# Filling a pipeline: sums into two banks with a later copy, and an addition moved ahead of a Newton iteration

**Profile.** The page is one execution under the profiler, slowest core; times in us unless marked ns, Lnnn a source line. Parts: engine busy times, 40 slices in busy tenths (PEclk is TensorE's granted clock), DMA queues, the critical chain, the costliest instruction groups (busy, mean ns, idle before and its releaser), DMA issues.

```text
span 1592.5 us, 35244 instructions
## 1 busy us (share of the span) xinstructions
PE 1493.7 (94%) x9461; PEld 592.8 (37%) x9461; DVE 1364.9 (86%) x4535; ACT 1043.4 (66%) x1663; POOL 671.1 (42%) x2180
## 2 busy tenths in 40 slices
PE   5888847779999999999999999999999999999997
PEld 2333312324343333433343433343434343433332
DVE  2888870589999999999999999999999999999995
ACT  4777725657676766767676766676766676655554
POOL 1444520654444444444444444444444444444410
PEclk8999965979999999999999999999999999999999
DMA  5888845468888888898888888898888888766776
GB/s 148 263 278 276 272 150 151 125 167 248 249 251 249 246 248 246 245 256 249 248 248 246 254 240 249 247 254 243 255 241 242 252 255 234 223 199 198 203 197 193
DMA packets 165442, 367.67 MB, mean 231 GB/s; under 512 B 33552, under 2 KB 136320, under 8 KB 165248
## 3 DMA queue, kind: packets, MB, share of 16 engines
q1 hardware_dynamic: 164128, 364.63, 78.9%
q10 hardware_dynamic: 1120, 0.80, 0.2%
HBM read 284.11 MB, written 54.59 MB: 213 GB/s over the span
## 4 chain that ended last, share of the span: by engine, by line
PE 77%; DVE 6%; issue 5%; POOL 5%; DMA 3%; SPq 3%; ACT 1%; POOLq 0%; DVEq 0%; ACTq 0%
PE z L755 22%; PE bank L769 21%; PE bank L682 8%; PE bank L521 5%; PE bank L719 5%; PE bank L536 4%; PE bank L528 3%; DMA c_scratch<-stat 3%; PE bank L766 2%; PE z L521 2%; PE bank L738 1%; POOL rtz L1342 1%; POOL rtz L1343 1%; SPq L509 1%; POOL rtz L1341 1%
## 5 line engine op out<-in xcount | busy, mean ns | idle before, releaser
L915 ACT ACTIVATE z<-z,b1s 128x896 f32<-128x896 f32 x448 | 421.3, 977 | 99.6 <-PE z L755 99.4
L1188 DVE TENSOR_TENSOR hs<-z,cbc 128x896 f32<-128x896 f32 x448 | 466.0, 1082 | 15.2 <-issue 8.4
L755 PE MATMUL z<-u,w1s 64*128 64x448 f32 x1792 | 401.5, 565 | 6.5 <-DVE hs L1188 6.3
L769 PE MATMUL bank<-hs,w2s 128*64 128x448 f32 x1792 | 403.4, 551 | 0.0
L755 PEld LDWEIGHTS z<-u,w1s 64*128 64x128 f32 x1792 | 153.6, 186 | 196.2 <-issue 118.1
L1380 POOL COPY cs<-cs 112x192 bf16<-112x192 bf16 x112 | 38.8, 347 | 372.5 <-DVE cs L1268 372.5
L895 ACT ACTIVATE stat<-bank 128x448 f32<-128x448 f32 x109 | 59.2, 543 | 182.1 <-PE bank L521 182.1
L769 PEld LDWEIGHTS bank<-hs,w2s 128*64 128x64 f32 x1792 | 107.5, 135 | 154.2 <-issue 127.1
L1341 POOL TENSOR_TENSOR rtz<-rt 112x8 f32<-112x8 f32 x336 | 66.8, 199 | 212.9 <-DVE rt L1169 195.3
L682 PE MATMUL bank<-xs,cw_pass 128*64 128x448 bf16 x1344 | 151.3, 361 | 0.0
L1388 POOL TENSOR_TENSOR x1t<-yr,xin 128x448 f32<-128x448 f32 x112 | 127.4, 1138 | 42.9 <-POOL rt L1344 29.4
(11 more groups left out here) (150 smaller groups left out, 2582.3 us busy)
## 6 DMA issues: line engine op xcount, KB each, us to landing
cbc<-c_scratch SPq DMA_DIRECT2D x224, 448.0 KB, 4.8
cbc<-c_scratch SPq DMA_DIRECT2D x448, 224.0 KB, 5.8
xin<-in_x_dram SPq DMA_DIRECT2D x168, 224.0 KB, 6.0
xs<-sg SPq DMA_DIRECT2D x448, 58.0 KB, 3.7
vt<-v_scratch SPq DMA_DIRECT2D x112, 224.0 KB, 6.9
out_dram<-ob SPq DMA_DIRECT2D x112, 224.0 KB, 5.7
v_scratch<-x1t SPq DMA_DIRECT2D x77, 224.0 KB, 3.0
xs<-in_x_dram SPq DMA_DIRECT2D x56, 224.0 KB, 3.8
```

The costliest lines, as they stand in the source:

```text
L755: pe.matmul(bank[2 * (m % 2) + i][:, :CH], w1s[rows, m * 128:(m + 1) * 128], u[rows, k, :], start=True, stop=True).then_inc(z_ps, 1)
L769: mm = pe.matmul(rows[i], w2s[:, m, :], hs[:, m, i, :], start=False, stop=(m == EP - 1))
L915: nc.scalar.activation(hidden, hidden, ACT.Gelu, bias=b1s[:, m:m + 1]).then_inc(h_done, 1)
L1188: nc.vector.tensor_tensor(hs[:, m, :, :], z[:, 2 * (m % 2):2 * (m % 2) + 2, 0:CH], cbc[:, b, m, :, :], ALU.mult).then_inc(s_done, 1)
```

**Old kernel.**

- time, median of 3 runs: 1595.82 us (1592.78 to 1599.5)
- the profiled execution: time, span: 1594.44 us, 1592.5 us
- busy: TensorE (PE), VectorE (DVE), ScalarE (ACT), POOL: 94%, 86%, 66%, 42%
- chain that ended last, by engine: PE 77%, DVE 6%, issue 5%, POOL 5%
- end of the first stage's statistics: 227 us
- filling of the second stage: about 232 to 342.6 us
- steady part, one slot: about 11.2 us

**Computes.**

```python
v = (x - mean_c(x)) / sqrt(var_c(x) + 1e-6)            # over channels
xn = batchnorm(v) * gamma + beta                       # over the whole batch
m = mean_c(abs(xn));  xb = sign(xn)
y = conv3x3(xb, sign(W)) + b
x1 = x + relu(y * box3x3(m) * alpha)                   # alpha: mean |W| of a filter
t = layernorm_c(x1, eps=1e-5)
probs = softmax(t @ router.T);  the two best, weights normalized to sum 1
out = x1 + t + sum_e combine[e] * (gelu(t @ w1[e] + b1[e]) @ w2[e] + b2[e])
```

**Patch.** In the early slots (-21 to -12) the sums of a slot go to one of two banks in turn; TensorE issues them at the start of the slot; ScalarE copies them one slot later, behind that slot's magnitude. In all filling slots POOL adds x before the Newton steps of the same slot, and no longer after them.

```diff
+def early(n):
+
+    return peeled(n) and n < -CONV
 
         def sums_bank(n):
-            return bank_of(n, y_b, bank[1])
+            return bank_of(n, y_b, bank[3] if early(n) and n % 2 else bank[1])
 
+        def slot_of(n):
+
+            return Pair(n // (2 * NCH), n // NCH % 2), n % NCH
+
...
     # TensorE, sums
-                    wait(pe, stat_done, n + MAG)
+                    wait(pe, stat_done, n + MAG - early(n))
...
     # TensorE, step
+                    if early(7 * tau.n + j):
+                        sums(tau, j)
                     on(tau, j, NORM, spread_rstd)
...
-                    sums(tau, j)
+                    if not early(7 * tau.n + j):
+                        sums(tau, j)
...
     # ScalarE, copy_sums
-                wait(act, stat_ps, min(n, TOTAL - ROUTE - 1) + MAG if peeled(n) else n + MAG)
+                wait(act, stat_ps, min(n, TOTAL - ROUTE - 1) + MAG - early(n))
...
     # ScalarE, step
+                    last = 7 * tau.n + j - 1
+                    if early(last) and not early(last + 1):
+                        copy_sums(*slot_of(last))
                     on(tau, j, WEIGH, gap_tanh)
...
                     on(tau, j, MAG, magnitude)
+                    if early(last) and early(last + 1):
+                        copy_sums(*slot_of(last))
                     on(tau, j, CENT, centred)
...
-                    copy_sums(tau, j)
+                    if not early(last + 1):
+                        copy_sums(tau, j)
...
     # POOL, step
                     on(tau, j, NORM, add_u)
+                    if filling(7 * tau.n + j):
+                        on(tau, j, CONV, add_x)
                     on(tau, j, RSTD, rstd)
-                    on(tau, j, CONV, add_x)
+                    if not filling(7 * tau.n + j):
+                        on(tau, j, CONV, add_x)
```

**Predicted.** The filling of the second stage was taken to set the time, with TensorE busy without a break behind it. The sum was +14 - 5.5, or 8 us: 1604 us, 1594 to 1611 in 8 of 10 cases.

**Outcome.** The kernel now needs 0.65% more time.

The changed kernel is slower: 1605.96 us (median of 6 runs, 1602.64 to 1607.66) against 1595.26 us for the kernel before (median of 6 runs); the ratio is 1.0065, 95% interval 1.0047 to 1.0083. The profiled execution spans 1603.5 us, before 1592.5 us.

A forecast was written before the change was run, and what follows sets the result against it.

The forecast's parts named there:

- POOL and VectorE would take turns, for about 14 us: Late slots of the filling: Newton steps wait for the addition of x, the addition for VectorE's gate; about 14 us lost.
- 2.4 us in each slot with routing: Late filling, four slots with routing: Newton steps 3.2 us later, less 0.9 us for the freed subtraction; about 2.4 us each.
- 1 to 1.5 us in each of the four slots before: Late filling, the four slots before those with routing: 1 to 1.5 us lost in each.
- 5 to 6 us saved in the early slots: Early filling: ScalarE's copy no longer waits for the sums; about 0.6 us saved in each of some nine slots.
- What the filling gains or loses reaches the end one for one: Filling of the second stage: gains and losses reach the kernel's end in full, because TensorE is busy without a break behind it.
- The way to the other side: Late slots: the chain runs through the centring that waits for the addition, the swap costs nothing, the early gain stays: 1590 us.

**Why the prediction was right, and where it missed.**

The forecast was 1604 us, slower: 14 us lost in the late filling less 5.5 us gained in the early filling. Measured were 1605.96 us against 1595.26 us. The main cause of the slowdown is POOL's new order: with it alone the kernel took 1606.78 us against 1592.83 us, 14 us more. Below, a slot is one step of the pipeline (slots -21 to -1 fill it, from -4 on with routing steps), the gate is VectorE's product that the addition of x takes in, and the root is the reciprocal root that VectorE guesses, POOL refines in its Newton steps and VectorE splits; times to the first result count from the first sign of the second stage.

- **POOL and VectorE would take turns, for about 14 us.** Right. With POOL's order alone the first result came 13.7 us later. Before, POOL began its Newton steps 0.08 us after VectorE's first guess and added x behind them, beside VectorE's split of the root. Now the addition of x stands ahead of them and waits for the gate, which VectorE does at the end of its slot. VectorE's wait for the root grew from 12.6 to 31.8 us over seven slots. When, in the changed kernel, the gate was moved right behind the guess, the Newton starts of four slots came 6.6 us closer together, the first result came 7.3 us sooner and the kernel took 1596.86 us: the wait for a late gate is about half of the loss. The rest fits the gate and the addition in line: 1.76 us from the guess to the Newton steps in place of 0.08, less 0.9 us for the freed subtraction, in each slot with routing.
- **2.4 us in each slot with routing.** Right: the distances from one slot's Newton steps to the next's grew by 2.28, 2.27, 2.27 and 2.30 us with POOL's order alone.
- **1 to 1.5 us in each of the four slots before.** Too little: the first Newton steps began 2.35 us later, and the next three distances grew by 0.88, 2.45 and 0.86 us, 6.5 us in all in place of 4 to 6. (The 2.45 belong to the slot in which VectorE also splits the box filter's result, four steps ahead of the gate.) Against that stood 1.9 us that the forecast had not: from the Newton steps of slot -1 to the first result it took 18.7 us in place of 20.7. About 0.9 us of that is the split of slot -1: its addition is already done, so the subtraction takes 0.21 us in place of 1.09, and from slot 0 on, where POOL has its old order, no addition stands ahead of the next Newton steps. Where the other 1 us comes from stays open. That 13.7 us is so near to 14 is therefore partly luck: 15.7 us were lost and 1.9 us came back.
- **5 to 6 us saved in the early slots.** This step failed by size. The wait of ScalarE's copy for the sums did go, but with the early part alone (two banks and the later copy, POOL's order as before) the first result came only 3.0 us sooner, and the time, 1591.88 us against 1592.83 us, is not clear of no change (ratio 0.9986 to 1.0003). The forecast took the slot of the queue that issues the shifts as 3.0 to 3.4 us; below the pace of 3.70 us that leaves 0.3 to 0.7 us a slot, and 0.6 us is near its upper end. With two loads beside the four shifts the queue's slot is 3.73 us, the pace that the kernel already had. With the early part alone and the loads of x taken out of those slots the shifts came 3.26 us apart and the kernel took 1589.01 us. A second part was lost on TensorE: the box filter's place in its program is now behind the sums of the same slot, so with the early part alone it began 30.8 us after the first sign, in place of 30.3, although the last signs before it came over 3 us sooner. The convolution did start 2.0 us sooner, but for a reason that the forecast had not: with one set of sums moved ahead, 5.34 us lay between the start of the box filter and that of the convolution, in place of 7.84.
- **What the filling gains or loses reaches the end one for one.** Right within 2 us. With POOL's order alone the first result came 13.7 us later and the time grew by 14.0; with the early part alone the first result came 3.0 us sooner and the median fell by 0.95. From the first result to the last the six profiles differ by up to 3.2 us (1226.5 to 1229.7 us), so single microseconds of the filling can't be followed to the end.
- **The way to the other side: the late chain runs through the centring that waits for the addition.** It does not. TensorE did wait for that addition before (8.5 us in six waits of the matmul on x1t) and hardly after (0.5 us in one), and the time grew all the same, because the chain ran over the root.

Why VectorE's subtraction cost so much beside the addition, the trace tells: before, it took 1.09 us while POOL's addition ran and ended at 310.28, the addition at 310.25; without the addition it takes 0.21 us. The Trainium skill, SBUF — State Buffer, section "SBUF: two separate sides", states for a VectorE instruction with two SBUF inputs and a GpSimd instruction that reads SBUF that the pair of ports they share is an "exclusive lock", "not a bandwidth split". The trace agrees: the small instruction ended 0.03 us after the large one.

**What to carry to other kernels.**

When two engines hand work to each other in every slot, a step moved ahead brings along whatever it waits for: look at the step's place in the other engine's program, not only at its own length. A step that runs beside the chain and slows one small instruction by 0.9 us can be cheaper than the same step in line (here, from the guess to the Newton steps, 3.25 us of routing steps, gate and addition). And before a wait is taken out of a pipeline, add up the next engine's slot with all its gaps: here the issuing queue, in the slots that also load x, stood at 3.73 us behind a pace of 3.70 us. When sums move ahead in an engine's program, see what they now stand in front of: here the box filter began no sooner for it.

**What the runs showed that was not expected.**

One queue's issue of six small and middle transfers in a slot (four shifts, two loads) takes 3.73 us, of which the transfers' own entries are 3.27 us (2.38 + 0.52 + 0.37); the gaps between them are the rest. Seven loads issued in one go while the queue was idle took 3.77 us, and moving them there, in the kernel with the early part alone, shortened it from 1591.88 to 1589.01 us, in a part where the trace of the kernel before shows ScalarE waiting for the sums.
